# Two attention streams on one core: dense products in runs of twelve

**Profiler page.** How to read it: one execution, slowest core, us unless ns; L and a number is a source line. 1 busy time by engine, 2 the same in 40 slices (tenths; PEclk the granted TensorE clock), 3 DMA queues, 4 the chain that set the end, 5 groups by cost and what they waited for, 6 DMA issues and landing times. The chain is left out here.

```text
span 2616.4 us, 43152 instructions
## 1 busy us (share of the span) xinstructions
PE 2472.2 (94%) x13984; PEld 1570.2 (60%) x13984; DVE 1767.5 (68%) x4221; ACT 1221.1 (47%) x3459; POOL 838.7 (32%) x1251
## 2 busy tenths in 40 slices
PE   5799999999999999988999999999999999899997
PEld 3455666666666566554556556555555555788885
DVE  5577877887787878879387776868787775321221
ACT  2355544444444444445366666666665655111111
POOL 2233444444444344333134443433333433000000
PEclk8889999999999999998999999999999987999998
DMA  8234211222232122122222122221211242610110
GB/s 334 86 105 108 102 64 62 97 82 98 82 106 80 67 82 82 62 91 96 102 86 98 69 76 92 94 100 52 90 64 69 88 159 78 252 66 35 37 37 17
DMA packets 101613, 238.34 MB, mean 91 GB/s; under 512 B 19688, under 2 KB 23784, under 8 KB 96784
## 3 DMA queue, kind: packets, MB, share of 16 engines
q1 hardware_dynamic: 101392, 235.60, 25.4%
HBM read 155.28 MB, written 80.30 MB: 90 GB/s over the span
## 5 line engine op out<-in xcount | busy, mean ns | idle before, releaser
L348 POOL TENSOR_SCALAR lay_w<-lay_w,lay_rs 128x128 f32<-128x128 f32 (+3 forms) x1024 | 684.0, 677 | 1309.9 <-DVE lay_rs L301 1309.1
L335 ACT ACTIVATE lay_w<-bank,lay_nmax 128x128 f32<-128x128 f32 (+3 forms) x1024 | 540.5, 528 | 856.0 <-DVE lay_nmax L288 849.6
L288 DVE TENSOR_REDUCE lay_nmax<-bank 128x1 f32<-128x128 f32 (+3 forms) x1024 | 492.5, 482 | 394.6 <-PE bank L238 392.1
L250 PE MATMUL bank<-all_ident,lay_w 128*128 128x128 f32 x2560 | 476.6, 288 | 13.5 <-ACT lay_pt L318 9.6
L250 PEld LDWEIGHTS bank<-all_ident,lay_w 128*128 128x128 f32 x2560 | 298.1, 144 | 244.0 <-issue 164.0
L649 DVE SCALAR_TENSOR_TENSOR lay_lut_w<-lay_eq,lay_lut,lay_lut_w 128x528 f32<-128x528 bf16 x480 | 412.8, 860 | 1.7
L318 ACT ACTIVATE lay_pt<-bank 128x128 f32<-128x128 f32 (+3 forms) x768 | 319.6, 416 | 75.3 <-PE bank L250 74.7
L234 PE MATMUL bank<-lay_kt,lay_qt 64*128 64x128 f32 (+3 forms) x1024 | 238.0, 494 | 15.5 <-ACT lay_w L335 14.0
L1626 PE MATMUL bank<-lay_f_h,lay_f_w 128*128 128x512 f32 (+1 forms) x1056 | 249.9, 391 | 0.0
L234 PE MATMUL bank<-lay_m_kt,lay_m_qt 32*128 32x256 f32 (+3 forms) x1024 | 237.0, 493 | 4.6 <-ACT lay_w L335 4.2
L1626 PE MATMUL bank<-lay_m_h,lay_m_wqkv 128*128 128x512 f32 x768 | 235.6, 421 | 0.0
(11 more groups left out here) (154 smaller groups left out, 2959.2 us busy)
## 6 DMA issues: line engine op xcount, KB each, us to landing
h_work<-lay_hh SPq DMA_DIRECT2D x60, 512.0 KB, 3.0
lay_h<-h_work SPq DMA_DIRECT2D x15, 2048.0 KB, 7.8
x_work<-lay_x SPq DMA_DIRECT2D x24, 1024.0 KB, 4.7
lay_x<-x_work SPq DMA_DIRECT2D x24, 1024.0 KB, 5.8
w_work<-lay_lut_w SPq DMA_DIRECT2D x32, 528.0 KB, 3.1
lay_f_w<-w_work SPq DMA_DIRECT2D x11, 1536.0 KB, 13.0
lay_m_h<-h_work SPq DMA_DIRECT2D x8, 2048.0 KB, 7.9
lay_lut_w<-in_idx_dram SPq DMA_DIRECT2D x32, 264.0 KB, 3.4
```

The costliest lines, as they stand in the source:

```text
L250: mm = pe.transpose(self.bank[self.TURNED[u % len(self.TURNED)]][:, to * P:(to + 1) * P], self.w[:, u % self.WR, m * P:(m + 1) * P], self. ...
L288: dve.tensor_reduce(self.nmax[:, u % self.SMALL:u % self.SMALL + 1], self.scores(u)[:, 0:n * P], AX, ALU.max, negate=True).then_inc(self.s ...
L335: act.activation(self.w[:, u % self.WR, 0:n * P], self.scores(u)[:, 0:n * P], ACT.Exp, bias=self.nmax[:, k:k + 1], accum_out=self.sums[:, ...
L348: pool.tensor_scalar(w, w, self.rs[:, k:k + 1], 1.0, ALU.mult, ALU.mult).then_inc(self.s_norm, 1)
```

**Starting point.**

| | before |
|---|---|
| time, median of 3 | 2607.7 us (2606.79 to 2611.9) |
| profiled execution, its span | 2618.2 us, 2616.4 us |
| TensorE busy | 2472.2 us, 94% of the span |
| VectorE busy | 1767.5 us, 68% |
| ScalarE busy | 1221.1 us, 47% |
| GpSimd busy | 838.7 us, 32% |
| TensorE busy from 600 to 1000 us (grouped stream) | 394.07 of 400 us, clock 1.00 |
| TensorE busy from 1400 to 1700 us (16-head stream) | 296.58 of 300 us, clock 1.00 |
| VectorE, ScalarE busy from 1400 to 1700 us | 229.91 us, 189.28 us |
| max of scores (VectorE, line 288) | 482 ns mean, 1024 of them |
| exponential, its accumulator read (ScalarE, line 335) | 528 ns, 196 ns mean |

**Reference program.**

```python
q, k, v = heads(h @ wq.T), heads(h @ wk.T), heads(h @ wv.T)   # projections
q, k = rope(q), rope(k)                                        # grouped attention only
p = softmax(where(causal, q @ k.T / sqrt(HD), min))            # scores, max, exp, sum
x = x + gate * ((p @ v) @ wo.T)                                # values, output projection
```

**Change tried.** In the grouped stream a job of the query or key and value projections had six products in each of two steps; it now has all twelve in the second, odd one. An output job had 3, 6 and 3 products in three steps and now has twelve in the last of the three. The order in which query and key tiles are transposed is exchanged, transposes stand in even steps, and the order of jobs on banks 6 and 7 follows. In the 16-head stream a job had three products in each of its four steps and now has twelve in the fourth.

```diff
-    SIDE = {6: (("q", 0), ("q", 1), ("q", 2), ("n", 0), ("q", 3), ("n", 2), ("o", 0), ("t", 1), ("t", 2), ("o", 2), ("t", 5)),
-            7: (("kv", 0), ("kv", 1), ("kv", 2), ("n", 1), ("kv", 3), ("n", 3), ("t", 0), ("o", 1), ("t", 3), ("t", 4), ("o", 3))}
-    O_AT, LAST_O_AT = (17, 21, 25, 29), (18, 20, 22, 24)
-    T_AT, N_AT = (19, 21, 23, 25, 27, 29), (11, 13, 15, 17)
+    SIDE = {6: (("q", 0), ("q", 1), ("q", 2), ("n", 0), ("q", 3), ("n", 2), ("o", 0), ("t", 2), ("t", 3), ("o", 2)),
+            7: (("kv", 0), ("kv", 1), ("kv", 2), ("n", 1), ("kv", 3), ("n", 3), ("t", 0), ("t", 1), ("o", 1), ("t", 4), ("t", 5), ("o", 3))}
+    NQT = HC // 2
+    O_AT, LAST_O_AT = (19, 23, 27, 31), (19, 21, 23, 25)
+    T_AT, N_AT = (18, 20, 22, 24, 26, 28), (11, 13, 15, 17)
...
-            for z in range(2):
-                at_step[4 * t + z] += [("q", t, 2 * z), ("q", t, 2 * z + 1)]
-                at_step[4 * t + 2 + z] += [("kv", t, 2 * z), ("kv", t, 2 * z + 1)]
+            at_step[4 * t + 1] += [("q", t, k) for k in range(KT)]
+            at_step[4 * t + 3] += [("kv", t, k) for k in range(KT)]
         for n, s in enumerate(o_at):
-            at_step[s] += [("o", n, 0)]
-            at_step[s + 1] += [("o", n, 1), ("o", n, 2)]
-            at_step[s + 2] += [("o", n, 3)]
+            at_step[s] += [("o", n, k) for k in range(KT)]
...
                     if n == 0:
+                        pe.wait_ge(s_qadd, TT * (i + 1))
+                    if n == NQT:
                         pe.wait_ge(s_kadd, 2 * TT * (i + 1))
-                    if n == GC:
-                        pe.wait_ge(s_qadd, TT * (i + 1))
...
                 if it is not None:
-                    heads_side(it, s // PARTS, s % PARTS)
+                    for k in (range(KT) if s % PARTS == PARTS - 1 else ()):
+                        heads_side(it, s // PARTS, k)
```

More of the change, by code:

```diff
@@ L1213, in take_turn @@
                 src = bank[6 if ("t", n) in SIDE[6] else 7]
-                if n < GC:
-                    act.activation(kt[:, i % 2, n, :], src[:, :], ACT.Copy).then_inc(s_qt, 1)
+                if n >= NQT:
+                    act.activation(kt[:, i % 2, n - NQT, :], src[:, :], ACT.Copy).then_inc(s_qt, 1)
                 else:
-                    act.activation(qt[:, i % 2, n - GC, :], src[:, :], ACT.Copy, scale=HD ** -0.5).then_inc(s_qt, 1)
+                    act.activation(qt[:, i % 2, n, :], src[:, :], ACT.Copy, scale=HD ** -0.5).then_inc(s_qt, 1)
             def take(it, j):
@@ L1668, in gqa_side @@
                     if n == 0:
+                        pe.wait_ge(s_qadd, TT * (i + 1))
+                    if n == NQT:
                         pe.wait_ge(s_kadd, 2 * TT * (i + 1))
-                    if n == GC:
-                        pe.wait_ge(s_qadd, TT * (i + 1))
                     for t in range(TT):
-                        src = kn[:, t, n, :, :].rearrange("p d e -> p (d e)") if n < GC else \
-                            qn[:, t, (n - GC) * P:(n - GC + 1) * P]
+                        src = kn[:, t, n - NQT, :, :].rearrange("p d e -> p (d e)") if n >= NQT else \
+                            qn[:, t, n * P:(n + 1) * P]
                         mm = pe.transpose(bank[b][:, t * P:(t + 1) * P], src, ident[:, :])
```

**Predicted.** TensorE was taken to bound both streams (98% and 99% busy). From 2607.7 us, minus 12 (breaks) and 15 (waits), plus 22 and 10 (stalls), it forecast about 2612 us, range 2585 to 2635.

**After the run.** Change in run time: +5.3%.

The changed kernel takes 2748.2 us (median), 1.053 times the 2609.3 us of the kernel before beside it (95% interval 1.051 to 1.055): 139 us slower. The prediction said 2612 us, 2585 to 2635.

A forecast was written before the change was run, and what follows sets the result against it.

The forecast's parts named there:

- Removed breaks save about 12 us: Both streams: about 640 breaks between kinds of matmul removed, 0.01 to 0.03 us each, 6 to 19 us won, say 12.
- Value products wait less, 15 us won: Grouped stream: nearly all of the value products' 13.8 us of waits go, plus a little of head transposes' waits: 15 us.
- 64 quads of steps stall by 0.35 us, 22 us: 16-head stream, small score tiles: the fourth turn waits for a bank ScalarE empties, 0.35 us in 64 quads: 22 us lost.
- 10 us for the output jobs of the grouped stream: Second half of the grouped stream's iterations: the same stall on a bank that ScalarE empties costs 10 us.
- The guess about VectorE's lookup terms: Small-score half of 16-head stream: a 0.86 us lookup term precedes the second max in most steps; bank free at 3.1-3.6 us.

**Why the prediction was wrong.**

**The main cause.** The dense products were the filler that held TensorE back from banks that the softmax chain had not yet released. Gathering all twelve of a 16-head job in its fourth step takes the filler out of three steps, and this costs about 112 of the 139 us: with only that part undone the kernel took 2636.2 us instead of 2748.2. It is their place and not the length of the run that costs: six products at the end of each even step took 2637.7 us, six in each odd step 2670.7 us, three in every step 2636.2 us. For runs of twelve this is seen only in the grouped stream, where the way from one score pair to the next took 4.82 us with one run of twelve and 4.83 us with two runs of six.

**"Removed breaks save about 12 us."** That breaks are nearly free, because a dense run hides part of its neighbour, was right; that 12 us are won is not shown. Where nothing waits, two runs of six take 4.83 us to the next scores and one of twelve 4.82: 0.01 us for the break, the low end of what was assumed. Half as many runs in the 16-head stream (six at the end of each even step) took 2637.7 us against 2636.2; second heads of score pairs started late by some 6 us more there, so a gain of a few us may lie under them.

**"Value products wait less, 15 us won."** The waits behind the steps without dense work did go: 9.4 us of them in twelve grouped iterations before, none with the projections put back. But the change empties other steps. The projections' run of twelve leaves the even step, so in two places of each iteration the value products stand right behind a turn and wait for its copy, 0.8 us in the case looked at: 19.1 us in the same iterations. This was not looked for. Putting the projections back gave 18 us (2636.2 to 2618.0).

**"64 quads of steps stall by 0.35 us, 22 us."** The prediction had one turn in every four steps (a quad) wait for a bank that ScalarE empties, in the half of the stream with small score tiles. This is the step that failed. The mechanism was named, and priced at a fifth of what it cost: the 16-head stream went from 917 to 1024 us. Three things were left out.
- Only one turn was followed. The second head of a score pair also waits, for the first exponential of the pair before, because there are three scores banks. In the second 16-head attention, in the second of every four score pairs, the second head started over 0.1 us late in 31 of 32 cases, against 8 before; over the whole stream second heads were late by 55.4 us in sum, against 25.7. Such a wait is mostly not shown as idle: one second head started 1.54 us late with 0.42 us of idle time. The turns waited for ScalarE's copies 24.4 us (3.0 before), and the transposes of the norm, which borrow the values bank, 17.1 us for its last reader (5.8 before).
- The steps with wide score tiles stall too, not only those with small ones: where scores are 512 wide, maximum (0.69 us), exponential (0.69) and the handovers between them take 1.59 us from the mask product to the second head of the next pair, while the first head of that pair starts 0.43 to 1.15 us after the mask product. In all 31 cases neither VectorE nor ScalarE did anything else in between: it is the bare latency of the chain.
- The clock. After one such late second head, with 0.42 us of idle time, the granted clock was 0.51 for 6.8 us, and twelve products took 5.47 us instead of 3.01. Inside the stream there were twenty stretches at the lower level, none in the kernel before and none with three products per step put back. With those at its ends they make 124 us against 45, by my estimate 39 of the 107 us. The Trainium skill, "TensorE: Matmul & The Clock Gate", section "A second HAM failure mode: psum-queue depth-cycling", says that frequent short idle times between groups of matmuls can make the clock go back and forth between its levels; this trace agrees by its twenty stretches, though one of them followed no wait over 0.1 us. The same page of the Trainium skill, section "HAM oscillation — how this bites in real kernels", counts half of the time at the lower level as lost; the 5.47 against 3.01 us is close to that, 45% of it.

**"10 us for the output jobs of the grouped stream."** The number looks right, and by luck. With the other two parts undone the kernel took 2618.0 us, 9 us above the kernel before. But in that run the waits of value products, 9.4 us in twelve of the 16 iterations, were gone as well, so the new waits cost more than the 9 us, by my estimate some 20 (9 and 16/12 of 9.4). They were also other ones than predicted: second heads of score pairs started late by 25.0 us in sum over twelve iterations, against 10.4, turns waited 4.9 us for GpSimd's scaled probabilities, and no wait for a bank that ScalarE empties is shown.

**The guess about VectorE's lookup terms**, that one stands ahead of the second maximum and delays the release, holds for turns and is a small part. In 20 of the 26 waits of turns for ScalarE's copy (20.0 of 24.4 us) the maximum had started 1.1 to 2.7 us after its scores were complete, with VectorE at other work most of that time; but lookup terms are only a part of this work. With compares and terms cut to 32 of 528 columns in the 16-head stream the changed order still cost 93 us there (972 against 879, one execution each) instead of 107; these waits fell from 24.4 to 16.9 us, and the second heads were as late as before (52.7 against 55.4 us).

**The range** left no room for a lower clock behind the stalls, nor for waits outside the turns. Its upper end, 2635 us, is already reached by the grouped part alone: with only that changed the kernel took 2636.2 us.

**What to carry to other kernels.**

Work that fills a bounding engine between the steps of a dependent chain is a spacer: before gathering it into longer runs, go through each pair of neighbours that will now touch, and ask whether the second one's bank is free by then. Runs of six products cost 33 us or nothing, only by whether they stood behind the odd or the even turn. A bounding engine that is 97% busy can have waits inside its busy time: compare the starts of instructions that should run side by side.

**What was not expected of the hardware.**

- Two heads' scores on separate rows of the array start together, 7 ns apart in the trace; when the second must wait, the pair can take two streams instead of one (1.92 us from first start to the mask product instead of 1.06, with 512 columns, at 1735.18 and 1701.08 us of the changed kernel), and the profile books most of it as busy.
- The granted clock fell to its lower level after an idle time of 0.42 us, with TensorE busy 6.32 of the 6.80 us before. Ahead of the other nineteen stretches stood single waits from 0.1 to 2.7 us, and once none over 0.1 us. What in TensorE's work sets it off is not shown.
- With VectorE's lookup work cut short, the 16-head stream of the kernel before took 879 us instead of 917 (one execution), though TensorE had been busy 97% of it. Its idle time fell from 29.7 us to 13.8, the lateness of second heads from 25.7 us to 14.3 and the time at the lower clock from 45 us to 30. GpSimd's own scalings, which were not changed, got shorter too: those of 128 columns took 396 ns instead of 481.
